# Another order of ScalarE, VectorE and GpSimd in the second and last steps of an attention kernel on 8 cores

### What is the reference?

```python
# layer 0, causal attention with 16 heads of 32 and one image key ahead of the words
qkv = x @ c_attn_w + c_attn_b
q, k_word, v_word = split(qkv)
k = concat([cond @ uk_w.T + uk_b, k_word]); v = concat([cond @ uv_w.T + uv_b, v_word])
scores = where(causal, q @ k.T / sqrt(32), -10000) + mask
x = x + (softmax(scores) @ v) @ c_proj_w + c_proj_b
# layer 1, modulated and demodulated linear layer
w = weight * cond[:, None, :] / sqrt(512)
w = w * rsqrt(sum(w * w, axis=2, keepdims=True) + 1e-8)
x = x + einsum('boi,bil->bol', w, x.reshape(b, 512, 128)).reshape(b, 128, 512)
```

### Which lines change?

In the second step (k = 1) ScalarE and VectorE take the attended values (aT) earlier, between the exponentials and between the halves of the split of wproj; the split of the second layer's weights, the first block transpose and the demodulation's root come later. The demodulation of pair 0 goes from the end of the second step to behind the first score copy of the third. In the steps from k = 6, ScalarE issues 4 of the second sequence's moves and not 8; the last x is loaded ahead of those moves, and the second half of q_lo is taken ahead of the block transpose. In the last step both remaining row maxima precede the first reciprocal; a quarter of the second sequence's normalization goes from GpSimd to ScalarE, GpSimd adds the bias first, and some copies, products and demodulations change places.

```diff
--- before.py
+++ after.py
@@ -207,6 +207,7 @@
         rz_done = sem("rz_done")
         norm_done = sem("norm_done")
         norm_dve = sem("norm_dve")
+        norm_act = sem("norm_act")
         blocks_done = sem("blocks_done")
         p_placed = [sem(f"p_placed{b}") for b in range(2)]
         turned = sem("turned")
@@ -229,7 +230,7 @@
 
 
         def moves_on_act(p, b):
-            return 0 if b == 0 else 8 if p.k else 4
+            return 0 if b == 0 else 8 if 0 < p.k < PAIRS - 2 else 4
 
         def move_block(engine, p, b, n):
             j, i = n // HC, n % HC
@@ -398,9 +399,12 @@
                 load_vrow(p.at(1))
                 if back:
                     move_p(p, 0)
-                move_p(p, 1)
+                if p.at(1).k < LAST.k:
+                    move_p(p, 1)
                 sp.wait_ge(xb_done, p.count(1, 1))
                 load_x(p.at(1))
+                if p.at(1).k == LAST.k:
+                    move_p(p, 1)
 
             run_pairs(step)
             store(LAST.at(-1))
@@ -507,6 +511,9 @@
 
                 if ahead and back:
                     keep_xT_lo(p.at(1))
+                if not ahead:
+                    pool.wait_ge(max_done, p.count(4, 2))
+                    add_bias(p)
                 if p.k == 0:
                     square_y()
                 normalize(p, 0, range(NC))
@@ -514,20 +521,18 @@
                     pool.wait_ge(unit_done, DROW + 1)
                     pool.wait_ge(p_placed[1], 256)
                     add_bias(p.at(-1))
-                if ahead and p.k > 1:
+                if ahead and back:
                     normalize(p, 1, range(1))
                 if back:
                     scale_y(p.at(-1), 0)
                 if not ahead:
-                    normalize(p, 1, range(2))
+                    normalize(p, 1, range(1, 2))
                 if back:
                     scale_y(p.at(-1), 1)
-                if not ahead:
-                    add_bias(p)
                 if p.k == 0:
                     floor_mask(p.at(1))
                 if ahead:
-                    normalize(p, 1, range(1 if p.k > 1 else 0, NC))
+                    normalize(p, 1, range(min(p.k, 1), NC))
                     if p.k == 1:
                         refine_demod_root()
                     if back:
@@ -672,23 +677,31 @@
                     return
                 exps(p, 2)
                 if p.k == 1:
-                    exps(p, 3)
+                    return finish_second_step(p)
                 keep_k_hi(p.at(1), 0)
                 keep_aT_hi(p.at(-1), 0)
-                if p.k == 1:
-                    keep_k_hi(p.at(1), 1)
                 keep_aT_hi(p.at(-1), 1)
-                if p.k > 1:
-                    exps(p, 3)
-                    keep_k_hi(p.at(1), 1)
+                exps(p, 3)
+                keep_k_hi(p.at(1), 1)
                 keep_yx_hi(p.at(-1), 0)
                 keep_yx_hi(p.at(-1), 1)
-                if p.k == 1:
-                    act.wait_ge(dn_step, 1)
-                    nc.scalar.activation(dn_r, dn_u, ACT.Sqrt).then_inc(dn_root, 1)
-                    act.wait_ge(proj_done, p.at(-1).count(2, 2))
                 keep_q_hi(p.at(1), 0)
                 keep_q_hi(p.at(1), 1)
+
+            def finish_second_step(p):
+
+                keep_aT_hi(p.at(-1), 0)
+                exps(p, 3)
+                keep_k_hi(p.at(1), 0)
+                keep_aT_hi(p.at(-1), 1)
+                keep_k_hi(p.at(1), 1)
+                keep_yx_hi(p.at(-1), 0)
+                act.wait_ge(proj_done, p.at(-1).count(2, 2))
+                keep_q_hi(p.at(1), 0)
+                keep_yx_hi(p.at(-1), 1)
+                keep_q_hi(p.at(1), 1)
+                act.wait_ge(dn_step, 1)
+                nc.scalar.activation(dn_r, dn_u, ACT.Sqrt).then_inc(dn_root, 1)
 
             def keep_aT_hi(p, b):
 
@@ -703,6 +716,14 @@
                 act.wait_ge(turned, NC * b + c + 1)
                 src, dst = turned_heads(b, c)
                 nc.scalar.activation(dst, src, ACT.Copy).then_inc(turned_act, 1)
+
+            def normalize_last(p):
+
+                act.wait_ge(rz_done, p.count(2, 2))
+                for h in range(HC):
+                    s = S[1][:, h, 0:P]
+                    last = nc.scalar.activation(s, s, ACT.Copy, scale=rz[:, 1, h:h + 1])
+                last.then_inc(norm_act, 1)
 
             def last_step(p):
 
@@ -713,8 +734,9 @@
                 keep_aT_hi(p.at(-1), 1)
                 exps(p, ROUNDS - 1)
                 keep_turned(0, 1)
+                normalize_last(p)
+                keep_turned(0, 3)
                 keep_yx_hi(p.at(-1), 0)
-                keep_turned(0, 3)
                 keep_yx_hi(p.at(-1), 1)
                 keep_turned(1, 1)
                 keep_aT_hi(p, 0)
@@ -910,12 +932,17 @@
                 dve.wait_ge(xhi_done, p.count(1, 0))
                 splits_low(xT_lo[:, p.slot], xT[:], xT_hi[:, p.slot]).then_inc(xlo_done, 1)
 
-            def keep_stage_lo(hi, lo, stage, hi_done, lo_done):
-
-                for half in range(2):
-                    n = slice(2 * half, 2 * half + 2)
-                    dve.wait_ge(hi_done, half + 1)
-                    splits_low(lo[:, n], stage[:, n], hi[:, n]).then_inc(lo_done, 1)
+            def keep_wp_lo(half):
+
+                n = slice(2 * half, 2 * half + 2)
+                dve.wait_ge(wp_hi_done, half + 1)
+                splits_low(wp_lo[:, n], wp_st[:, n], wp_hi[:, n]).then_inc(wp_lo_done, 1)
+
+            def keep_l_lo(half):
+
+                n = slice(2 * half, 2 * half + 2)
+                dve.wait_ge(l_hi_done, half + 1)
+                splits_low(l_lo[:, n], l_stage[:, n], l_hi[:, n]).then_inc(l_lo_done, 1)
 
             def take_demod_sum():
 
@@ -965,24 +992,24 @@
                 keep_v(p, 1)
                 row_max(p, 3)
                 invert_sum(p, 0)
-                keep_stage_lo(wp_hi, wp_lo, wp_st, wp_hi_done, wp_lo_done)
+                keep_wp_lo(0)
+                keep_aT_lo(p.at(-1), 0)
+                keep_wp_lo(1)
+                invert_sum(p, 1)
                 keep_k_lo(p.at(1), 0)
-                keep_aT_lo(p.at(-1), 0)
-                invert_sum(p, 1)
+                keep_aT_lo(p.at(-1), 1)
                 keep_k_lo(p.at(1), 1)
-                keep_stage_lo(l_hi, l_lo, l_stage, l_hi_done, l_lo_done)
-                keep_aT_lo(p.at(-1), 1)
-                transpose_blocks(p, 0)
                 first_residual(p.at(-1), 0)
+                keep_l_lo(0)
                 first_residual(p.at(-1), 1)
+                keep_l_lo(1)
                 keep_yx_lo(p.at(-1), 0)
                 keep_yx_lo(p.at(-1), 1)
+                keep_q_lo(p.at(1), 0)
+                transpose_blocks(p, 0)
+                keep_q_lo(p.at(1), 1)
                 invert_demod_root()
-                keep_q_lo(p.at(1), 0)
-                keep_q_lo(p.at(1), 1)
                 transpose_blocks(p, 1)
-                dve.wait_ge(dn_newton, 4)
-                demodulate(p.at(-1), A)
 
             def step(p, back, ahead):
 
@@ -994,6 +1021,9 @@
                     return last_step(p)
                 for r in range(ROUNDS - 1):
                     keep_scores(p, r)
+                    if p.k == 2 and r == 0:
+                        dve.wait_ge(dn_newton, 4)
+                        demodulate(p.at(-2), A)
                     row_max(p, r)
                 keep_scores(p, ROUNDS - 1)
                 invert_sum(p, 0)
@@ -1028,26 +1061,26 @@
                 keep_v(p, 0)
                 keep_scores(p, 3)
                 row_max(p, 2)
+                row_max(p, 3)
                 invert_sum(p, 0)
-                row_max(p, 3)
                 keep_v(p, 1)
+                first_residual(p.at(-1), 0)
                 keep_aT_lo(p.at(-1), 1)
-                first_residual(p.at(-1), 0)
                 keep_turned(0, 0)
                 demodulate(p.at(-2), A, range(0, 1))
                 invert_sum(p, 1)
                 normalize_last(p, 2)
-                normalize_last(p, 3)
                 first_residual(p.at(-1), 1)
                 keep_turned(0, 2)
+                normalize_last(p, 3)
+                keep_turned(1, 0)
                 keep_yx_lo(p.at(-1), 0)
-                keep_turned(1, 0)
                 keep_yx_lo(p.at(-1), 1)
+                keep_turned(1, 2)
+                keep_aT_lo(p, 0)
                 demodulate(p.at(-2), A, range(1, 2))
-                keep_aT_lo(p, 0)
-                keep_turned(1, 2)
+                keep_aT_lo(p, 1)
                 first_residual(p, 0)
-                keep_aT_lo(p, 1)
                 demodulate(p.at(-1), A, range(0, 1))
                 keep_yx_lo(p, 0, y_hi, y_lo)
                 first_residual(p, 1)
@@ -1233,7 +1266,9 @@
                 hi, lo = attended(q)
                 for half in range(2):
 
-                    pe.wait_ge(alo_done, q.count(4, 2 * b + (half + 1 if q.k == LAST.k else 2)))
```

(11 more changed lines are left out.)

### What does the profiler show before the change?

One profiled execution on the slowest core, in us unless ns is written; L12 is line 12 of the kernel. 1 busy time (PEld: TensorE's weight loads), 2 busy tenths in 40 slices (PEclk: granted clock), 3 DMA queues, 4 the chain that ended last, 5 costly groups with the idle time before them and its releaser, 6 DMA issues.

```text
span 322.6 us, 8053 instructions; the slowest of 8 cores (318.2 to 322.6 us)
## 1 busy us (share of the span) xinstructions
PE 300.1 (93%) x2934; PEld 262.0 (81%) x2934; DVE 270.8 (84%) x847; ACT 180.6 (56%) x700; POOL 130.6 (40%) x119
## 2 busy tenths in 40 slices
PE   7898998998789999999999999999999998878896
PEld 7786697787587889888997999798988897666686
DVE  0737898998889998899879997999889988799673
ACT  2725888788054974097427762495429730975220
POOL 2000055309294429413870559052922292058200
PEclk9995999999999999999999999999999999999999
DMA  6989625540645704571357315750454135300103
GB/s 182 284 252 231 233 72 139 150 122 1 230 101 145 255 26 105 147 225 68 73 147 204 118 41 125 184 192 18 100 148 154 61 89 139 103 0 2 65 3 130
DMA packets 23576, 40.85 MB, mean 127 GB/s; under 512 B 4800, under 2 KB 7744, under 8 KB 23152
## 3 DMA queue, kind: packets, MB, share of 16 engines
q1 hardware_dynamic: 21040, 36.92, 39.8%
q10 hardware_dynamic: 2496, 3.41, 4.2%
HBM read 21.41 MB, written 4.23 MB: 79 GB/s over the span
## 4 chain that ended last, share of the span: by engine, by line
PE 54%; DVE 22%; ACT 6%; DMA 5%; issue 4%; POOL 4%; ACTq 2%; SPq 2%; DVEq 0%
PE B L1161 9%; DVE S L782 6%; DMA xb<-in_wqkv 5%; PE att L1071 5%; PE att L1072 5%; PE att L1073 5%; PE A L1071 5%; PE att L1180 5%; PE A L1072 4%; PE A L1073 4%; ACT S L579 4%; DVE S L771 3%; PE B L1071 3%; POOL S L472 3%; PE B L1073 3%
## 5 line engine op out<-in xcount | busy, mean ns | idle before, releaser
L579 ACT ACTIVATE S<-S,nmax 128x129 f32<-128x129 f32 x256 | 99.4, 394 | 60.9 <-DVE nmax L782 51.8
L472 POOL TENSOR_TENSOR S<-S,rz 128x512 f32<-128x512 f32 x62 | 73.3, 1207 | 119.5 <-DVE rz L791 119.5
L782 DVE CUSTOM_DVE_ANT_0 S<-S,maskb 128x129 f32<-128x129 f32 x256 | 76.9, 364 | 2.9 <-DVE S L771 0.2
L579 ACT ACTIVATION_READ_ACCUMULATOR S<-S,nmax 128x1 f32 x256 | 48.9, 191 | 0.0
L1071 PE MATMUL att<-xT_hi,w_hi 128*128 128x256 f32 x168 | 48.2, 287 | 0.0
L1072 PE MATMUL att<-xT_lo,w_hi 128*128 128x256 f32 x168 | 47.5, 283 | 0.0
L1073 PE MATMUL att<-xT_hi,w_lo 128*128 128x256 f32 x168 | 47.5, 283 | 0.0
L771 DVE TENSOR_TENSOR S<-att,causal_scale 128x1032 f32<-128x1032 f32 x32 | 39.3, 1227 | 3.2 <-issue 1.7
L1071 PE MATMUL A<-yx_hi,l_hi 128*128 128x256 f32 x112 | 32.0, 286 | 2.5 <-DVE yx_lo L732 2.5
L1071 PEld LDWEIGHTS att<-xT_hi,w_hi 128*128 128x128 f32 x168 | 32.2, 191 | 1.4 <-issue 1.2
L1072 PEld LDWEIGHTS att<-xT_lo,w_hi 128*128 128x128 f32 x168 | 32.2, 192 | 0.2
(11 more groups left out here) (172 smaller groups left out, 764.2 us busy)
## 6 DMA issues: line engine op xcount, KB each, us to landing
pT<-pB SPq DMA_DIRECT2D x112, 64.0 KB, 2.0
xin<-in_x SPq DMA_DIRECT2D x8, 512.0 KB, 5.4
vrow<-v_rows SPq DMA_DIRECT2D x8, 512.0 KB, 4.1
xT<-in_xt SPq DMA_DIRECT2D x7, 512.0 KB, 6.9
out<-xb SPq DMA_DIRECT2D x7, 512.0 KB, 6.0
pT<-wp_st ACTq DMA_DIRECT2D x48, 64.0 KB, 2.1
pT<-wp_st SPq DMA_DIRECT2D x48, 64.0 KB, 2.1
S<-in_wqkv SPq DMA_DIRECT2D x4, 512.0 KB, 8.2
```

The lines of the kernel that those rows point to most:

```text
L472: nc.gpsimd.tensor_tensor(s, s, rz[:, b, heads].unsqueeze(2).to_broadcast([P, HC, P]), ALU.mult).then_inc(norm_done, 1)
L579: last = nc.scalar.activation(S[b][:, h, :], S[b][:, h, :], ACT.Exp, bias=nmax[:, b, h:h + 1], scale=-1.0, accum_out=zsum[:, b, h:h + 1])
L782: last = nc.vector.tensor_tensor_reduce(out=S[b][:, h, :], in0=S[b][:, h, :], in1=maskb[:, p.slot, b, :], scale=1.0, scalar=HIGHEST, op0=A ...
```

### How long did it take before?

| what | before |
|---|---|
| median of 3 runs | 326.18 us |
| profiled execution | 324.29 us; span of its slowest core 322.6 us |
| TensorE busy | 300.1 us, 93% |
| VectorE / ScalarE / GpSimd busy | 84% / 56% / 40% |
| TensorE busy, 60 to 110 us (second step and start of third) | 9.80, 8.61, 7.40, 9.17, 9.23 of each 10 us |
| TensorE busy, 265 to 315 us (last step) | 9.05, 8.63, 8.11, 7.50, 9.58 of each 10 us |
| TensorE busy, 315 to 323 us | 4.61 of 8 us |
| granted clock, 60 to 315 us | 1.00 in each of the stretches looked at |
| transfer pT<-pB | 0.59 us to issue (median), 2.0 us to land |
| value products of pair 1 (in the third step) | 110.22 and 111.23 us |

### Faster or slower?

Faster: a run takes 3.0% less time than it did.

The changed kernel took 314.38 us (median of 4 runs, 313.83 to 316.04); the kernel before, run beside it, 325.31 us (322.95 to 341.84). The ratio is 0.970, 95% interval 0.966 to 0.974: faster by 3.0%, about 9.7 us. The median of before is the middle of all its runs, the ratio comes from undisturbed ones alone. The forecast of 320.5 us (316.5 to 325.5) was too slow.

The account below looks back on a forecast made before the run. TensorE, busy 93% of the span, was taken to bound the kernel. Credits of 2.5 us in the second step and 2.5 us in the last gave 325.5 - 5.0 = 320.5 us, range 316.5 to 325.5 us.

Parts of the forecast that it names:

- That only TensorE's idle time can be won: Stretches the change touches: no product removed, so only TensorE idle, about 5.8 us (60-110 us) and 7.1 us (265-315 us).
- The second step, 2.5 us net: Second step: 2.5 us credited net of the later block transpose, including the earlier first score copy of the third step.
- The wait of 3.7 us for the low attended values: Second step: TensorE's 3.7 us wait for the low part of the attended values, most of it expected to go.
- The late block transpose: Second step: first block transpose (2.30 us at 83.65 us) now behind q_lo, expected some 7 us later.
- the price feared from it: Its 16 moves hold SyncE 9.4 us more; second sequence's moves land near 109 us, about when TensorE wants them.
- The last step, 2.5 us of 7.1 us: Last step: 2.5 us credited of TensorE's 7.1 us idle between 265 and 315 us.
- 3.4 us from ScalarE's fewer moves: Last step: four moves on ScalarE instead of eight (6.89 us) start its exponentials and attended values 3.4 us sooner.
- 3 us of VectorE time from row maxima without GpSimd beside them: Last step: row maxima took 1.12 us beside GpSimd, 0.29 otherwise; starting GpSimd behind them saves about 3 us of VectorE.
- The bias on GpSimd, held against the change: Last step: GpSimd's bias now meets earlier row maxima; counted against the savings, with no size of its own.
- the waits that the forecast named: Last step: TensorE waits of 1.8, 1.4 and 1.4 us, behind VectorE work, taken as those that matter.

### Why was the prediction wrong?

**The main cause.** The kernel became 3.0% faster chiefly because VectorE, behind which TensorE waited in the last step, got its work done earlier there. The largest single part is that GpSimd's work of this step no longer collides with VectorE's. With GpSimd's part put back (the reciprocal that releases GpSimd ahead of the last row maximum, the bias behind the normalizations, no quarter of them on ScalarE) the kernel took 321.56 us, ratio 0.992 to the kernel before, where the full change has 0.970; made alone on the kernel before, this part gave 321.86 us, ratio 0.990. In the stretch from the first block transpose of step 6 to the last demodulation, which shrank by 7.0 us in the median of the cores, it is worth 3.9 us undone (on the core whose clock held) and 3.2 us alone. The one line that sets the last row maximum ahead of the reciprocal is about half of it: with it alone moved back the kernel took 316.99 us, ratio 0.983, and the stretch was 2.0 us longer. Before, four of the last eight row maxima took 1.12 us and not 0.29, each as long as one of GpSimd's normalizations of about 1.04 us that ran beside it; each further piece of VectorE's queue came later by that, and TensorE waited 1.8 us for the low attended values behind them.

**That only TensorE's idle time can be won** was right for most of it. In the last stretch, on the slowest cores, TensorE's idle time fell from 7.2 to 0.8 us; the other 1.0 us of the 7.4 us is busy time, 56.7 to 55.7 us, for the same work at a granted clock of 1.00. Why busy time fell was not looked into.

**The second step, 2.5 us net,** was taken some 1 us too high. With the new second step alone the kernel took 322.75 us, ratio 0.995 (0.992 to 0.998), 1.5 us less. The wait of 3.7 us for the low attended values went, as foreseen. The late block transpose came 4.4 us later and not 7, and the price feared from it was not paid: it shifted its sixteen moves from 85.97 to 90.40 us and the last move of the second sequence on SyncE to 106.9 us, but the value products, at 108.3 and 109.2 us, waited for none of them. Two other prices were. The first score copy of the third step did come earlier, by 3.4 us (94.47 us against 97.90), but the demodulation (2.15 us) now stands behind it, so that the second copy came only 1.9 us earlier and TensorE waited 2.1 us for it, where it had waited 0.6 us. And the granted clock fell to about 0.5 over 2 us on five of the eight cores, on four behind the wait of 2.0 us for yx_lo and on one behind the wait for this copy. From the value product of pair 0 to that of pair 1 these five took 40.25 to 40.75 us, the three others 39.4 us; before, the six cores that kept the clock took 41.0 to 41.1 us.

**The last step, 2.5 us of 7.1 us,** is the step that failed: this term of the sum was too small by 4.5 us, as the stretch shrank by 7.0 us in the median of the cores (7.4 us on the slowest). The forecast listed 3.4 us from ScalarE's fewer moves and 3 us of VectorE time from row maxima without GpSimd beside them, and then credited 2.5 us in all; it gave no working for this discount and named only the bias against it. The runs give 2.0 us at full clock for the row maxima and 2.1 us for step 6's part. Besides, two terms were put at nothing or below: the new order of the last step, 1.4 us, and the rest of GpSimd's part with the bias in it, 1.9 us. TensorE's waits in this stretch fell from 7.1 to 0.7 us. The chain of waits of before, which had been there to read, ran from 285 to 300 us almost wholly on VectorE, so that time saved there was time saved at the end. The sum also starts from 325.5 us, which is no measured time; it lies close to the measured 325.31 us, and nothing hangs on it.

**The bias on GpSimd, held against the change,** was no price. Before, it ran beside VectorE's yx_lo; now it runs beside a score copy:

```profile
296.66 2.80 POOL L482 TENSOR_TENSOR xin<-xin,pbias 128x1024 f32<-128x1024 f32 x1
297.77 2.25 DVE L732 TENSOR_TENSOR yx_lo<-yx,yx_hi 128x512 fp32r<-128x512 f32 x1
...
272.33 1.23 DVE L793 TENSOR_TENSOR S<-att,causal_scale 128x1032 f32<-128x1032 f32 x1
272.50 2.40 POOL L486 TENSOR_TENSOR xin<-xin,pbias 128x1024 f32<-128x1024 f32 x1 [6.65 <-DVE nmax L804]
```

The copy out of PSUM took 1.23 us as ever, and the two halves of yx_lo now take 1.28 us together, where one alone had taken 2.25 us. The Trainium skill, in "SBUF — State Buffer", section "Who interferes with whom", says that a VectorE instruction with two SBUF inputs contends with a GpSimd instruction that reads SBUF, while one with at most one SBUF input does not. The traces agree on both halves: 1.12 us against 0.29 us for the maxima (both inputs in SBUF), 1.23 us with and without GpSimd for the copy from PSUM.

**The clock was no part of the last stretch's gain.** Before, this stretch took 62.78 to 63.95 us, depending on the core, and after 56.45 to 56.50 us on all eight. It is tempting to put that spread down to the clock, which fell on two of the cores before, to 0.50 over 2 us, about the end of a wait of 1.4 to 1.5 us. But the slowest core kept 1.00 throughout and took 63.87 us, as long as one of these two (63.86 us), since a slower TensorE found the low attended values ready where the others waited 1.7 to 1.8 us for them. The spread follows how long eight moves held ScalarE, as the parts below show. Where parts were put back it was different: there a fall cost 1.0 to 1.6 us.

**The parts nearly add.** In that stretch, by the median of the cores, undoing GpSimd's part cost 5.1 us, undoing step 6's 2.1 us and undoing the new order 1.4 us: 8.6 us for a gain of 7.0 us. But the 5.1 us hold a fall of the clock on seven cores; with the 3.9 us of the core that kept it the sum is 7.4 us. With step 6 put back (eight moves on ScalarE, the last x loaded behind the moves, the second half of q_lo behind the block transpose) the kernel took 319.28 us, ratio 0.980; with the order put back (residual, demodulations, copies and TensorE's last value product in their old places) 315.90 us, ratio 0.977. Each of TensorE's longer waits of before came back with one part:

| TensorE waited for | before | with one part put back |
|---|---|---|
| last half of q_lo | 0.9 us | 1.0 us, step 6 |
| v of the first sequence | 0.3 to 1.5 us | up to 1.4 us, step 6 |
| low attended values of the pair before | 1.7 to 1.8 us, six cores | 2.3 to 2.4 us, the one line of GpSimd's part |
| copy of turned weights (pT) | 1.2 us | 1.4 to 1.5 us, order |
| yx_lo | 1.4 us | 1.7 to 2.1 us, GpSimd's part (not with its one line alone) |

Two of these are not among the waits that the forecast named; on the slowest core before they read:

```profile
PE att L1065 <- DVE pT L836: 1.2, 1, 1.2
PE att L1180 <- DVE aT_lo L751: 0.9, 1, 0.9
```

How GpSimd's remaining share divides between the earlier bias and the quarter on ScalarE was not tried, nor was step 6's between its moves and q_lo; the trace puts 0.9 us on the wait for q_lo, and the moves' part follows their length core by core: 5.84 us of moves with 0.3 us of waiting for v, 6.89 us with 1.4 us, 7.01 us with 1.5 us.

### What carries over to other kernels?

- Before discounting a saving on a helper engine, read the chain of waits in that stage: here it ran on that engine nearly without a break, and the savings went to the end almost whole, up to the idle time of the bounding engine there.
- Look at which pairs of instructions run side by side on VectorE and GpSimd. A release (here one reciprocal) placed a few instructions later let short VectorE work pass first, and GpSimd's bias cost nothing beside copies from PSUM.
- Look at all cores before putting a spread down to the clock. Here the spread before was that of ScalarE's moves, while in three of the partly changed kernels falls of the clock, on one to seven cores, bent the size of a part by 1.0 to 1.6 us; the cores that keep it give the cleaner sum.

### What did the runs show of the hardware?

- The granted clock may fall behind a wait that is quite short, on some cores of one execution and not on others: with GpSimd's part put back it was 0.57 on core 0 after 2.4 us of waiting, and stayed 1.00 on core 7 of the same profile after 2.3 us. A fall cost 0.9 to 1.6 us where TensorE's work set the pace behind it, and nothing where TensorE would have waited again (63.86 us with it and 63.87 us without, on two cores before).
- Row maxima of 0.29 us and GpSimd normalizations of about 1.0 us hold each other up: while four normalizations ran (4.33 us, 4.04 us without the maxima), exactly four maxima took 1.12 us. VectorE lost 3.3 us by it and GpSimd 0.3 us.
- The same eight transfers issued from ScalarE's queue took from 5.84 to 7.01 us on the cores of one execution (before); four of them, after the change, took 2.40 to 2.54 us.
